# Another order of work for the third step of a pipelined attention and feed-forward kernel

### What does this kernel compute?

```python
def _L0_xattn_ref(x, pos_encod, ...):
    emb = x + pos_encod                        # pos_encod is ctx
    q, k, v = emb @ wq + bq, emb @ wk + bk, emb @ wv + bv
    w = pos_bias * (abs(i - j) < 64)
    ek, ew = exp(k - max_k), exp(w - max_w)
    y = sigmoid(q) * einsum(ew, ek * v) / einsum(ew, ek)
    a = _layer_norm(y @ wo + bo + emb, gamma, beta)                  # "mid"
    return _layer_norm(relu(a @ w1 + b1) @ w2 + b2 + a, gamma, beta)  # "ff"

def _L0_ffn_ref(x, W_r, W_k, W_v, mu_r, mu_k):
    xr = mu_r * x + (1.0 - mu_r) * x_prev      # x_prev: x one token earlier
    xk = mu_k * x + (1.0 - mu_k) * x_prev
    return sigmoid(xr @ W_r.T) * (square(relu(xk @ W_k.T)) @ W_v.T)

x = x + tanh(g_xattn) * _L0_xattn_ref(_layernorm(x), ctx, ...)       # "head"
x = x + tanh(g_ffn) * _L0_ffn_ref(_layernorm(x), ...)                # "fin"
```

### What does the change do?

Four things, all for the third step (a = 0) alone. VectorE turns the squares of the last norm ("fin") before the first inverse, and makes the low part of the sums within the first inverse. ScalarE does the key exponentials and the high part of `xk` between the scaled copies for `xk` and those for `xr`. The low part of `xk` is made by VectorE, right behind the turning of the key squares and ahead of `mix_r`; GpSimd no longer makes it. The head norm of element e (statistics on VectorE and GpSimd, the normalising on ScalarE) comes later on all three engines, GpSimd scales `a_rows` before it sums the embedding, and ScalarE normalises "mid" before it makes the squares' high part.

```diff
--- before.py
+++ after.py
@@ -756,20 +756,23 @@
                     emb_square_low(pool, d)
                 if has(d):
                     emb_plus_bo(d, 1 - p)
-                if a == 0:
-                    y_low(pool, i)
-                pool.wait_ge(xr_done, DC * (a + 1))
                 if a > 0:
-                    y_low(pool, i)
-                xk_low(pool, a)
+                    pool.wait_ge(xr_done, DC * (a + 1))
+                y_low(pool, i)
+                if a > 0:
+                    xk_low(pool, a)
                 xr_low(pool, a)
-                if has(e):
+                if a > 0 and has(e):
                     stats("head", e)
                 stats("mid", i)
                 sq_low(pool, a)
+                if a == 0:
+                    stats("head", e)
+                    scale_a(i, p)
                 if has(e):
                     make_emb(pool, e, p)
-                scale_a(i, p)
+                if a > 0:
+                    scale_a(i, p)
                 x_plus_beta(b)
                 if has(d):
                     ek_low(pool, d)
@@ -1250,15 +1253,21 @@
                     sums_low(i, 0)
                     first_step(i, p)
                     return
-                inverse(i, 0)
                 if a == 0:
                     turn_fin_squares(a)
-                inverse(i, 1, lambda: sums_low(i, 1))
+                    inverse(i, 0, lambda: sums_low(i, 1))
+                    inverse(i, 1)
+                else:
+                    inverse(i, 0)
+                    inverse(i, 1, lambda: sums_low(i, 1))
                 gate_inverse(i)
                 make_y(i)
                 if a == 0:
                     key_max(d)
                 mix_k(a)
+                if a == 0:
+                    turn_key_squares(d)
+                    xk_low(dve, a)
                 mix_r(a)
                 if is_last(i):
                     last_step(i, p, a, b)
@@ -1267,14 +1276,14 @@
                     key_max(d)
                     if has(e):
                         head_stats(e)
-                turn_key_squares(d)
-                if a == 0:
-                    head_stats(e)
+                    turn_key_squares(d)
                 attention_sum(i, p)
                 hidden_low(b, 2)
                 square(a)
                 normalise_mid(i)
                 turn_mid_squares(i)
+                if a == 0:
+                    head_stats(e)
                 sum_keys(d)
                 hidden_low(b, 3)
                 gate_ffn(a)
@@ -1565,11 +1574,13 @@
                         act.activation(by_columns(tile(out, c, T)), by_squares(fin_square)[:, TT * c:TT * (c + 1)], ACT.Copy,
                                        scale=scale).then_inc(done, 1)
 
-            def scaled_copies(n):
+            def scaled_copies(n, between=None):
                 act.wait_ge(vec_landed, 16)
                 after(act, sq_lo_done, n)
                 after(act, gated_done, n)
                 scaled_copy(n, xk, C_MUK, mu_k_done)
+                if between is not None:
+                    between()
                 act.wait_ge(emb_lo_done, most(n + 4, BATCH))
                 scaled_copy(n, xr, C_MUR, mu_r_done)
 
@@ -1732,24 +1743,36 @@
                     sums_high(i, 1)
                 else:
                     y_high(i)
+                def keys_and_mixed():
+                    exp_keys(d)
+                    mixed_high(a)
+
                 turned_copy(a)
-                scaled_copies(a)
-                if a > 0:
+                if a == 0:
+                    scaled_copies(a, keys_and_mixed)
+                else:
+                    scaled_copies(a)
                     y_high(i)
-                mixed_high(a)
+                    mixed_high(a)
                 mixed_r_high(a)
                 if is_last(i):
                     last_step(i, a, b)
                     return
-                exp_keys(d)
+                if a > 0:
+                    exp_keys(d)
                 hidden_high(b, 2)
                 relu_k(a)
-                if has(e):
-                    normalise("head", e, x_in)
-                square_high(a)
+                if a > 0:
+                    if has(e):
+                        normalise("head", e, x_in)
+                    square_high(a)
                 normalise("mid", i, res)
+                if a == 0:
+                    square_high(a)
                 tanh_r(a)
                 hidden_high(b, 3)
+                if a == 0:
+                    normalise("head", e, x_in)
                 ek_high(d)
                 a_high(i)
                 exp_q(d, 2)
```

### What did one profiled run look like?

How to read it: one execution, slowest core, us unless ns; L and a number is a source line. 1 busy time by engine, 2 the same in 40 slices (tenths; PEclk the granted TensorE clock), 3 DMA queues, 4 the chain that set the end, 5 groups by cost and what they waited for, 6 DMA issues and landing times.

```text
span 449.3 us, 8151 instructions
## 1 busy us (share of the span) xinstructions
PE 433.1 (96%) x2892; PEld 393.4 (88%) x2892; DVE 378.6 (84%) x769; ACT 286.9 (64%) x453; POOL 291.8 (65%) x230
## 2 busy tenths in 40 slices
PE   8999999999979999999999999999999999999995
PEld 7888798889869888898989888998989998998985
DVE  5898878989778979799797979799788877679877
ACT  3682654848475578745977477745976387629373
POOL 3766856554768557894778647895677543783642
PEclk9999999999989999999999999999999999999999
DMA  8840420451234750448215661436313331011002
GB/s 283 282 140 4 134 76 2 140 150 52 93 98 139 199 141 1 140 126 216 93 49 161 187 151 31 142 101 193 96 42 100 104 103 39 1 48 47 3 0 95
DMA packets 43498, 47.23 MB, mean 105 GB/s; under 512 B 8513, under 2 KB 39745, under 8 KB 43457
## 3 DMA queue, kind: packets, MB, share of 16 engines
q1 hardware_dynamic: 42368, 45.13, 33.4%
q10 hardware_dynamic: 1088, 1.57, 1.0%
HBM read 30.76 MB, written 15.93 MB: 104 GB/s over the span
## 4 chain that ended last, share of the span: by engine, by line
POOL 26%; issue 21%; PE 17%; DVE 10%; ACT 2%; DMA 1%; SPq 0%; POOLq 0%; ACTq 0%; DVEq 0%
PE ps L1855 17%; POOL ek_lo L242 4%; POOL ev_lo L242 3%; POOL x_beta L650 3%; DVE hid_lo L1147 3%; POOL emb L354 2%; POOL xk_lo L242 2%; POOL a_rows L650 1%; DVE xk L1070 1%; POOL rs_fin L630 1%; POOL rs_ff L630 1%; POOL nmr_fin L633 1%; POOL rs_mid L630 1%; POOL ve_ff L621 1%; DVE xk L922 1%
## 5 line engine op out<-in xcount | busy, mean ns | idle before, releaser
L1855 PE MATMUL ps<-w_hi,hid_hi 128*128 128x256 f32 x248 | 61.0, 282 | 0.0
L1855 PE MATMUL ps<-w_lo,hid_hi 128*128 128x256 f32 x248 | 60.8, 282 | 0.0
L1630 ACT ACTIVATE hid_hi<-ps,b 128x512 fp32r<-128x512 f32 x60 | 37.7, 680 | 23.1 <-PE ps L1855 23.0
L1855 PE MATMUL ps<-a_hi,w_hi 128*128 128x512 f32 x128 | 50.8, 397 | 0.0
L1855 PE MATMUL ps<-a_hi,w_lo 128*128 128x512 f32 x128 | 50.7, 396 | 0.0
L242 POOL TENSOR_TENSOR ek_lo<-y,ek_hi 128x1024 fp32r<-128x1024 f32 x13 | 36.2, 2782 | 21.3 <-DVE xr L1070 17.5
L1855 PEld LDWEIGHTS ps<-w_hi,hid_hi 128*128 128x128 f32 x248 | 46.7, 188 | 0.6 <-issue 0.2
L1855 PEld LDWEIGHTS ps<-w_lo,hid_hi 128*128 128x128 f32 x248 | 46.7, 188 | 0.3
L1147 DVE SCALAR_TENSOR_TENSOR hid_lo<-ps,neg_b,hid 128x512 fp32r<-128x512 f32 x60 | 41.3, 737 | 3.3 <-ACT hid L1636 3.2
L1636 ACT ACTIVATE hid<-hid_hi,neg_b 128x512 f32<-128x512 f32 x60 | 40.0, 722 | 0.0
L1855 PE MATMUL ps<-w_hi,hid_lo 128*128 128x256 f32 x248 | 36.0, 285 | 1.0 <-DVE hid_lo L1147 0.4
(11 more groups left out here) (287 smaller groups left out, 1414.5 us busy)
## 6 DMA issues: line engine op xcount, KB each, us to landing
x_in<-in_x SPq DMA_DIRECT2D x8, 512.0 KB, 4.7
emb<-in_ctx SPq DMA_DIRECT2D x8, 512.0 KB, 4.0
x_beta<-in_x SPq DMA_DIRECT2D x8, 512.0 KB, 4.4
out<-out_sb SPq DMA_DIRECT2D x7, 512.0 KB, 4.4
key_room<-norm SPq DMA_DIRECT2D x6, 512.0 KB, 2.6
y<-key_room SPq DMA_DIRECT2D x24, 128.0 KB, 2.9
fin_room<-xk SPq DMA_DIRECT2D x6, 512.0 KB, 2.6
out_sb<-fin_room SPq DMA_DIRECT2D x24, 128.0 KB, 2.9
```

Of the source, the lines that this page charges most:

```text
L1630: act.activation(tile(hi, b, T), bank(relu_pair(n, q), b), ACT.Relu, bias=b1[:, m:m + 1]).then_inc(hid_hi_done, 1)
L1855: return pe.matmul(o, s, m, start=start, stop=stop, skip_group_check=True)
```

### How fast was the old version?

| | |
|---|---|
| time, median of 3 | 451.56 us |
| profiled execution's own time | 450.98 us |
| its span in the profile | 449.3 us |
| mean granted clock of TensorE | 0.996 |
| TensorE matmuls busy | 433.1 us, 96% |
| VectorE busy | 378.6 us, 84% |
| ScalarE busy | 286.9 us, 64% |
| GpSimd busy | 291.8 us, 65% |

### Faster or slower?

Change in run time: -0.28%.

| | before | after |
|---|---|---|
| time, median of 9 runs | 451.47 us | 449.93 us |
| ratio to the kernel before | | 0.9972, 95% interval 0.9959 to 0.9985 |
| span of the profiled execution | 449.3 us | 448.0 us |
| mean granted clock in it | 0.996 | 0.999 |

The changed kernel is faster by 0.28%, which is 1.26 us by the ratio and 1.5 us by the medians.

A forecast was written before the change was run, and what follows sets the result against it. The prediction took TensorE as the bound where the change acts: about 3.2 us ahead after the value products, but waiting about 2.2 us for the kept values, leaving 1.1: 451.56 - 1.1 = 450.5 us, range 448.6 to 452.0.

The forecast's parts named there:

- TensorE would arrive about 3 us early and wait: Third step: TensorE about 3.2 us ahead when the value products end, most of it not kept.
- a new wait of 2.2 us for the kept values: Step four: TensorE waits about 2.2 us for VectorE's kept values, which come about 1.1 us earlier; 0.30 us before.
- The short waits ahead: Third step: TensorE pays back about 1.6 us, at the attention sum and the late low parts of gates and squares.
- the wait for the key exponentials and the slow products behind it: Third step: about 4.0 us lie in TensorE's 2.44 us wait and the twelve products at granted clock 0.50 and 0.70.
- the wait for the sums' low part: Third step: 0.8 us more where TensorE waits for the low part of the sums, now an inverse earlier.
- what holds VectorE: Third step: VectorE waits for GpSimd's embedding, ending near 142.8 against 141.71 us; only the output sum ends about 1.1 us earlier.
- where the change acts, TensorE is the bound: Third step: TensorE works almost without a pause except at the 2.44 us wait for the key exponentials.
- the price of the low clock: Third step: twelve products behind the key-exponential wait took 4.42 us, against 2.8 at the full clock.
- The way to the other side: Step four: the new 2.2 us wait might bring the low clock, losing another 1.6 us, 452.0 us; slower given 0.12.
- the full gain: Whole kernel: without the embedding chain in the way, the full 3.2 us would show, 448.4 us.

### Why was the prediction right, and which step of it was wrong?

**The main cause.** The kernel became 0.28% faster (449.93 for 451.47 us, ratio 0.9972) because a row of GpSimd operations comes through 1.25 us earlier in the third step, and with it VectorE's kept values (`res`, to which it adds the bias of the value products), for which TensorE waits at the start of the fourth. The row begins with the low part of the feed-forward's squares and ends with `x_beta`. Counted from the start of the step, the squares' low part starts 2.93 us earlier. It hung on VectorE: before the change VectorE stood 2.38 us for the key exponentials (TensorE 2.44 us), and behind that wait it worked without a pause to the square itself, whose key products had been ready for 1.42 us when it got there. The key exponentials moved alone bring the squares' low part 1.00 us forward, everything but the move of the head norm 1.58 us; the other 1.35 us come with the head statistics, which no longer stand ahead of the square on VectorE. On GpSimd they now stand behind the squares' low part and take 1.68 us back. What is left, 1.25 us, is found at each later mark: the end of `x_beta`, the end of the kept values, and about the time. With the embedding sum cut to a quarter of its width in the changed kernel (1.66 us less on GpSimd, at the same place in the order) the time fell by another 1.3 us, to 448.54, and the kept values came 1.61 us earlier.

**Right in size, in part by luck: TensorE would arrive about 3 us early and wait.** The forecast had it 3.2 us ahead when the value products end, a new wait of 2.2 us for the kept values, and 1.1 us left. From the start of the step, the products behind the value products start 2.95 us earlier (35.31 for 38.26), the wait was 2.00 us, and 1.25 us were left. By its own terms the wait should have been put at 2.4 us (the 0.30 us of before, and 3.2 less 1.1), not at 2.2; with the measured terms it comes out: 0.30 + 2.95 - 1.25 = 2.00. The short waits ahead, put at 1.6 us, were 1.52. But the lead is not made up as the forecast had it, from the wait for the key exponentials and the slow products behind it (4.0 us) and the wait for the sums' low part (0.8). Where only the key exponentials were moved TensorE's lead was 1.00 us (37.26 for 38.26), and with everything but the move of the head norm it was 0.84 us (37.42, in a trace with the low clock). The other 2 us came with the head statistics, off VectorE ahead of the attention sum, for which TensorE waits; the forecast named no gain for that.

**Right: what holds VectorE.** The forecast had VectorE wait for the embedding, made on GpSimd behind the head statistics. Its end was put at 142.8 us and came at 143.12 (142.81 on the clock of the trace before, as the step started 0.31 us later), and the output sum (`out_sb`) was to end 1.1 us earlier, with `x_beta` on GpSimd; it ended 1.08 us behind `x_beta` as before, 1.25 us earlier in the step. The output sum reads two operands from SBUF and took 3.22 us where the gate, with one of its operands in PSUM, took 1.21. By the Trainium skill (SBUF — State Buffer, section on the two separate sides) a VectorE operation with two SBUF inputs and a GpSimd operation that reads SBUF hold a shared pair of ports exclusively, the second waiting until the first is through. The traces agree: the output sum ends 1.08 to 1.09 us behind `x_beta` in all eight traces, and the GpSimd operation that starts in the meantime takes 3.38 to 3.43 us for its usual 2.40.

**Wrong: "where the change acts, TensorE is the bound".** It was 96% busy and waited only 0.30 us at the start of the fourth step, and I took that for a bound. It was not, before the change either. With eight value products less on TensorE in each of three later steps of the kernel before, 2.9 us of work behind the squares, the kernel took 451.35 us, as before (ratio 1.0004), and TensorE's wait at the next weighing grew from 0.29 to 1.25 us. With the embedding sum cut to a quarter on GpSimd in the same three steps, 5.0 us of work, it took 447.31 us (ratio 0.9918). The pace of 51.44 us a step is set by a loop over several engines. By the profile's chain it goes from `x_beta` on GpSimd over VectorE's last norms to the low part of the hidden layer, which TensorE needs 6.8 us into the step, through 7.1 us of TensorE's products, and over VectorE and GpSimd to the squares' low part, the embedding and the next `x_beta`. The weighing is not in it: with the embedding sum of the third step cut in the kernel before, TensorE began to weigh 0.9 us later behind the kept values than before, and the next kept values still came after 51.46 us. The cuts show GpSimd's part of the loop and the slack of TensorE; the rest is read from the chain and was not cut. TensorE's slack is small, 0.9 to 1.3 us a step, and with the three embedding sums cut it was the bound from then on, at 50.1 to 50.3 us in the later two steps. The Trainium skill (Perfetto Trace Analysis, section on identifying the most-contended engine) says to optimize first the engine of highest occupancy, and to judge TensorE by its weight loads and MFU rather than by matmul time. Here the weight loads were busy 88%, VectorE 84% and GpSimd 65%, and GpSimd's work was what paid; the measurement decides.

The sum came out all the same, because it went along the kept values. The same wrong picture failed a test of its own: it allowed at most 0.5 us for the embedding sum of the third step cut in the kernel before, and 1.1 us came.

**Wrong: the price of the low clock.** The forecast counted 1.6 us for the twelve products at the low clock and said that 4.0 us lay in the wait and behind it. Four traces have the old order up to that place, as three of the experiments change only what comes later. In two of them the granted clock fell behind the wait, and in two it stayed at 1.00 and TensorE then stood 1.01 us for the attention sum on VectorE. The squares' low part started at 34.73 and 34.69 us of the step with the low clock and at 34.58 and 34.62 us without it. The products behind the value products started at 38.26 and 38.22 us with it, and at 38.10 and 38.15 without. So the low clock cost at most 0.16 us of the 1.6 there: VectorE was later than the slow products. The times show no loss by it either. Of 18 executions of the kernel before, the thirteen with a mean granted clock of 0.997 or less took 450.62 to 451.32 us, and the five with 0.998 or more 451.54 to 451.73; of 13 others, the eleven and the two overlap (450.83 to 451.92 us, and 451.22 and 451.89).

**The way to the other side** was that the clock might fall behind the new wait of about 2 us. The granted clock stayed at 1.00 there. With the head norm alone put back where it was, the wait for the attention sum was 2.65 us, and the clock did fall, to the lower of its two levels (0.50, 1.2 GHz) from 132 to 134 us; the median of that kernel was still 449.64 us, no slower than the whole change. The 3.2 us named as the full gain were never within reach by the head norm alone: with it back, the kept values came 1.56 us earlier than in the kernel before.

**What the parts are worth.** The key exponentials between the two pairs of scaled copies, alone, gave 450.29 us (ratio 0.9981, interval 0.9971 to 0.9990), about two thirds of the gain; the kept values came 0.99 us earlier. Everything but the move of the head norm brought them 1.56 us earlier, the whole change 1.25: the move took 0.31 us back in the trace, and nothing that the times can tell. The last norm's squares first, the earlier low part of the sums and the low part of `xk` on VectorE were not run one by one; together they are the 0.57 us between 0.99 and 1.56.

### What carries over to other kernels?

A busy engine with short waits is not yet the bound: look which result ends its last wait in each step and follow that result back over the other engines, and cut a little work on either side to see which cut shortens the step. Where two engines wait for the same result, see which of them is without slack behind it. In a software pipeline, price a change by how much earlier a result of the loop comes at the end of the step, and measure it from the start of the step, since the start itself moves by some tenths. An operation put behind the head of a dense row, as the head statistics here, costs its whole length, however idle the engine is on average.

### What was not expected of the hardware?

The same wait was followed by different clocks. In four traces of the same order of work up to that place, TensorE stood 2.44, 2.37, 2.34 and 2.27 us for the key exponentials. Behind the first two the granted clock of the next windows of 2 us was 0.50 and 0.70, and 0.50 and 0.67; behind the other two it stayed at 1.00. It stayed at 1.00 behind the wait of 2.00 us in the changed kernel as well, and with the head norm put back a wait of 2.65 us was followed by 0.80, 0.50 and 0.84. In each case TensorE had been working up to the wait and stood still in it. What decides it, these traces do not show.

A GpSimd operation of a quarter of the width took 0.74 us for 2.40 us, so 1.66 us and not three quarters of 2.40, which is 1.80, came back.
